# Wide attention's lead-in: six projection pieces in six banks, with a semaphore for each piece

**Trace summary.** One profiled execution on the slowest core, in us unless ns is written; L12 is line 12 of the kernel. 1 busy time (PEld: TensorE's weight loads), 2 busy tenths in 40 slices (PEclk: granted clock), 3 DMA queues, 4 the chain that ended last, 5 costly groups with the idle time before them and its releaser, 6 DMA issues. The chain is left out here.

```text
span 1897.9 us, 21581 instructions
## 1 busy us (share of the span) xinstructions
PE 1598.9 (84%) x7245; PEld 995.8 (52%) x7245; DVE 1209.1 (64%) x2558; ACT 914.6 (48%) x1633; POOL 429.1 (23%) x362
## 2 busy tenths in 40 slices
PE   4888699996999999987946996978798988699787
PEld 2443377772444444456833554866575755344443
DVE  4664699994566666646564555647786967666344
ACT  2566377782344444423322663335565756266422
POOL 2221233320000000003221322214243432322110
PEclk8899799997999999998766998778989989799879
DMA  6000111101222333300013000001010000300000
GB/s 203 17 1 1 67 34 45 34 1 34 67 67 67 76 77 78 70 1 4 1 45 67 1 1 7 1 15 64 12 45 23 23 1 1 67 1 1 1 1 11
DMA packets 28562, 63.13 MB, mean 33 GB/s; under 512 B 6667, under 2 KB 9125, under 8 KB 27941
## 3 DMA queue, kind: packets, MB, share of 16 engines
q1 hardware_dynamic: 28021, 60.59, 11.7%
q10 hardware_dynamic: 432, 1.18, 0.3%
HBM read 26.62 MB, written 0.52 MB: 14 GB/s over the span
## 5 line engine op out<-in xcount | busy, mean ns | idle before, releaser
L1132 DVE TENSOR_REDUCE neg_max<-bank 128x1 f32<-128x512 f32 (+3 forms) x384 | 216.0, 618 | 146.0 <-PE bank L1035 90.8
L1196 ACT ACTIVATE probs<-bank 128x512 f32<-128x512 f32 (+3 forms) x384 | 192.5, 544 | 119.8 <-PE bank L1066 76.8
L1710 PE MATMUL bank<-operands,KS 128*128 128x512 f32 x768 | 224.4, 402 | 12.8 <-DVE operands L1750 12.7
L1750 DVE TENSOR_TENSOR operands<-att_feat,operands 128x512 fp32r<-128x512 f32 x256 | 224.1, 875 | 0.5
L1760 DVE TENSOR_TENSOR att_feat<-att_feat,bank 128x512 f32<-128x512 f32 x256 | 175.2, 685 | 49.0 <-ACT att_feat L1734 39.2
L1693 PE MATMUL bank<-QM,KS 128*128 128x512 f32 x512 | 205.5, 405 | 0.0
L1035 PE MATMUL bank<-KS,QM 96*128 96x512 f32 (+3 forms) x384 | 163.4, 476 | 43.7 <-ACT KS L1186 36.7
L1018 POOL TENSOR_SCALAR KS<-att_feat,consts 96x512 fp32r<-96x512 f32 x72 | 111.3, 1560 | 297.5 <-PE bank L1066 153.0
L1710 PEld LDWEIGHTS bank<-operands,KS 128*128 128x128 f32 x768 | 140.4, 188 | 57.9 <-DVE operands L1750 29.1
L1066 PE MATMUL bank<-QM,KS 128*128 128x512 f32 (+3 forms) x384 | 148.9, 421 | 24.4 <-ACT QM L1177 22.1
L1722 ACT CAST operands<-att_feat 128x512 fp32r<-128x512 f32 x256 | 156.8, 613 | 9.7 <-DVE att_feat L1760 9.6
(11 more groups left out here) (300 smaller groups left out, 2850.1 us busy)
## 6 DMA issues: line engine op xcount, KB each, us to landing
probs<-in_experts SPq DMA_DIRECT2D x32, 512.0 KB, 3.4
KS<-operands SPq DMA_DIRECT2D x96, 128.0 KB, 2.4
att_feat<-operands SPq DMA_DIRECT2D x63, 128.0 KB, 3.1
sel<-operands SPq DMA_DIRECT2D x48, 128.0 KB, 2.4
QM<-operands SPq DMA_DIRECT2D x24, 128.0 KB, 2.4
gate_parts<-operands SPq DMA_DIRECT2D x24, 128.0 KB, 2.4
weights<-in_weights SPq DMA_DIRECT2D x1, 2560.0 KB, 16.5
weights<-in_weights SPq DMA_DIRECT2D x1, 1992.0 KB, 7.3
```

The source lines that it names most:

```text
L1132: ins = dve.tensor_reduce(o, bank[:, MX_BANKS[n % NX], 0:keys], X_AXIS, ALU.max, negate=True)
L1196: act.activation(probs[:, kt % 2, j, lo:S], bank[:, ST_BANKS[m % NS], lo:S], ACT.Exp, scale=scale).then_inc(*exp_done.up())
L1710: ins = pe.matmul(bank[:, 6 + hf, :], weight_part(n, w)[:, fs], h_part[:, m % 4, x, :].bitcast(F32R), start=False, stop=(n == first + expe ...
L1750: dve.tensor_tensor(h_part[:, i % 4, 1, :].bitcast(F32R), h_buf[:, i % 3, :], h_part[:, i % 4, 0, :], ALU.subtract).then_inc(*lo_ok.up())
```

**Timings so far.**

| | before |
|---|---|
| median of 3 runs | 1899.14 us (1895.84 to 1900.28) |
| the profiled execution: its own time, its span | 1899.66 us, 1897.9 us |
| mean granted TensorE clock | 0.904 |
| TensorE matmul busy | 1598.9 us (84%) |
| VectorE busy | 1209.1 us (64%) |
| ScalarE busy | 914.6 us (48%) |

**Computes.**

```python
def _L1_attn_ref(x, gamma, Wq, Wkv, W_bilinear, Wo):
    ...
    q = xn @ Wq
    kv = xn @ Wkv
    k, v = jnp.split(kv, 2, axis=-1)
    ...
    q = apply_rotary(q, cos, sin) * DHEAD ** (-0.5)
    k = apply_rotary(k, cos, sin)
    kt = jnp.einsum('bhnd,hde->bhne', k, W_bilinear)
    sim = jnp.einsum('bhid,bhjd->bhij', q, kt)
    attn = jax.nn.softmax(sim, axis=-1)
    out = jnp.einsum('bhij,bhjd->bhid', attn, v)
    out = out.transpose(0, 2, 1, 3).reshape(b, n, INNER)
    return out @ Wo
```

**Change tried.** In the lead-in each piece of units 0 and 1 has a bank of its own (banks 2 to 7). TensorE's order of pieces there becomes Q, KK, V, RQ, RK, BIL; ScalarE copies V ahead of the high parts; VectorE forms both cosine parts ahead of both rotations. Each piece has its own two semaphores, for done and for read. The first uses of banks 2 to 6 in `turn_maxima`, `scores` and `values` wait for unit 1's pieces to have been read. From unit 2 on all pieces use bank 7, in the order of before.

```diff
--- before.py
+++ after.py
@@ -617,11 +617,14 @@
         Q, RQ, KK, RK, BIL, V = range(6)
         PIECE_AT = {0: Q, 1: RQ, 2: KK, 3: RK, 5: BIL}
         MAXIMA_AT = {2: (0,), 3: (1, 2), 4: (3,), 5: (4, 5), 6: (6, 7)}
-        (proj_done, proj_read, cos_done, rot_done, hi_done, lo_done, m_clear, mx_done, mx_used, mp_done, mt_done,
+        (cos_done, rot_done, hi_done, lo_done, m_clear, mx_done, mx_used, mp_done, mt_done,
          m_ready, st_done, exp_done, pv_done, res_copied, att_done, inverted) = (signals(n) for n in (
-             "proj_done", "proj_read", "cos_done", "rot_done", "hi_done", "lo_done", "m_clear", "mx_done", "mx_used",
+             "cos_done", "rot_done", "hi_done", "lo_done", "m_clear", "mx_done", "mx_used",
              "mp_done", "mt_done", "m_ready", "st_done", "exp_done", "pv_done", "res_copied", "att_done",
              "inverted"))
+        proj_done, proj_read = ([signals(f"{n}{i}") for i in range(6)] for n in ("proj_done", "proj_read"))
+        ORDER = (Q, RQ, KK, RK, BIL, V)
+        FIRST_BANK = {Q: 2, RQ: 3, KK: 4, RK: 5, BIL: 6, V: PJ}
         op_loaded = [[signals(f"op_loaded{s}{j}") for j in range(2)] for s in range(2)]
         step_sig = signals("dve_step")
         part_buf = operands[:, :, :].rearrange("p n t -> p (n t)").rearrange("p (s n t) -> p s n t", s=2, n=4)
@@ -630,6 +633,10 @@
 
         def slot(u):
             return u % 2
+
+        def pj(u, piece):
+
+            return bank[:, FIRST_BANK[piece] if u < 2 else PJ, :]
 
         def raw(u, n):
             return (q_feat, k_feat)[n][:, slot(u) * HF:(slot(u) + 1) * HF]
@@ -674,20 +681,27 @@
                     p_, b = units[u]
                     c = slice(p_ * P, (p_ + 1) * P)
                     x = hat_feat[:, b * S:(b + 1) * S]
-                    if 6 * u + piece:
-                        pe.wait_ge(*proj_read.at(6 * u + piece))
+                    if u < 2:
+                        if u == 1:
+                            pe.wait_ge(*proj_read[piece].at(1))
+                    elif piece == Q:
+                        pe.wait_ge(*proj_read[V].at(u))
+                    else:
+                        pe.wait_ge(*proj_read[ORDER[ORDER.index(piece) - 1]].at(u + 1))
+                    if u < 2 and piece in (RQ, RK):
+                        pe.wait_ge(*proj_read[Q if piece == RQ else KK].at(u + 1))
                     if piece == BIL:
                         pe.wait_ge(*rot_done.at(2 * u + 2))
                     if piece == V:
                         for q in range(QT):
-                            ins = pe.matmul(bank[:, PJ, q * P:(q + 1) * P], x[:, q * P:(q + 1) * P],
+                            ins = pe.matmul(pj(u, V)[:, q * P:(q + 1) * P], x[:, q * P:(q + 1) * P],
                                             W("l1_wv", c.start, c.stop), start=True, stop=True)
                     else:
                         w, operand = {Q: (W("l1_wq", c.start, c.stop), x), KK: (W("l1_wk", c.start, c.stop), x),
                                       RQ: (K("rot"), raw(u, 0)), RK: (K("rot"), raw(u, 1)),
                                       BIL: (W("l1_bil", c.start, c.stop), raw(u, 1))}[piece]
-                        ins = pe.matmul(bank[:, PJ, :], w, operand, start=True, stop=True)
-                    ins.then_inc(*proj_done.up())
+                        ins = pe.matmul(pj(u, piece), w, operand, start=True, stop=True)
+                    ins.then_inc(*proj_done[piece].up())
 
                 def maxima(u, i):
                     j, q = divmod(i, QT)
@@ -705,6 +719,8 @@
 
                 def turn_maxima(u):
                     pe.wait_ge(*mp_done.at(u + 1))
+                    if u == 0:
+                        pe.wait_ge(*proj_read[BIL].at(2))
                     for q in range(QT):
                         ins = pe.transpose(bank[0:66, MISC, q * P:(q + 1) * P], max_wide[:, q, :], ident)
                     ins.then_inc(*mt_done.up())
@@ -714,6 +730,8 @@
                     m = u * NG + n
                     if n == 0:
                         pe.wait_ge(*m_ready.at(u + 1))
+                    if m < 2:
+                        pe.wait_ge(*proj_read[(Q, RQ)[m]].at(2))
                     if m >= 2:
                         pe.wait_ge(*exp_done.at(m - 1))
                     for ab in range(2):
@@ -724,6 +742,9 @@
                 def values(u, kt):
                     p_, b = units[u]
                     pe.wait_ge(*exp_done.at(u * NG + 2 * kt + 2))
+                    if kt == 0 and u == 0:
+                        pe.wait_ge(*proj_read[KK].at(2))
+                        pe.wait_ge(*proj_read[RK].at(2))
                     if kt == 0 and u >= 1:
                         pe.wait_ge(*res_copied.at(u))
                     for j in range(2):
@@ -737,7 +758,7 @@
                     ins.then_inc(*pv_done.up())
 
                 for u in range(2):
-                    for piece in range(6):
+                    for piece in (Q, KK, V, RQ, RK, BIL):
                         project(u, piece)
                 for i in range(NG):
                     maxima(0, i)
@@ -762,20 +783,20 @@
             def _(act):
                 def copy_piece(u, piece):
                     p_, b = units[u]
-                    act.wait_ge(*proj_done.at(6 * u + piece + 1))
+                    act.wait_ge(*proj_done[piece].at(u + 1))
                     if piece == V:
                         act.copy(values_of(u)[:, b * QT:(b + 1) * QT, :],
-                                 bank[:, PJ, :].rearrange("p (t n) -> p t n", n=P)).then_inc(*proj_read.up())
+                                 pj(u, V).rearrange("p (t n) -> p t n", n=P)).then_inc(*proj_read[V].up())
                     else:
-                        act.copy(raw(u, 0 if piece == Q else 1), bank[:, PJ, :]).then_inc(*proj_read.up())
+                        act.copy(raw(u, 0 if piece == Q else 1), pj(u, piece)).then_inc(*proj_read[piece].up())
 
                 def high(u, n):
                     if n == 0:
                         act.wait_ge(*rot_done.at(2 * u + 1))
                         act.copy(part(u, 0, 0).bitcast(F32R), raw(u, 0)).then_inc(*hi_done.up())
                     else:
-                        act.wait_ge(*proj_done.at(6 * u + BIL + 1))
-                        act.copy(part(u, 1, 0).bitcast(F32R), bank[:, PJ, :]).then_inc(*hi_done.up())
+                        act.wait_ge(*proj_done[BIL].at(u + 1))
+                        act.copy(part(u, 1, 0).bitcast(F32R), pj(u, BIL)).then_inc(*hi_done.up())
 
                 def maxima_rows(u):
                     act.wait_ge(*mt_done.at(u + 1))
@@ -801,9 +822,9 @@
                 for u in range(2):
                     copy_piece(u, Q)
                     copy_piece(u, KK)
+                    copy_piece(u, V)
                     high(u, 0)
                     high(u, 1)
-                    copy_piece(u, V)
                 maxima_rows(0)
                 for u in range(NU):
                     for n in range(NG):
@@ -828,16 +849,17 @@
                 step = steps(dve, step_sig)
 
                 def cosines(u, n):
-                    dve.wait_ge(*proj_read.at(6 * u + (Q, KK)[n] + 1))
+                    dve.wait_ge(*proj_read[(Q, KK)[n]].at(u + 1))
                     if u >= 1:
                         dve.wait_ge(*rot_done.at(2 * u + n - 1))
                     dve.tensor_tensor(cos_buf[:, n, :], raw(u, n), K("l1_cos"), ALU.mult).then_inc(*cos_done.up())
 
                 def rotate(u, n):
-                    dve.wait_ge(*proj_done.at(6 * u + (RQ, RK)[n] + 1))
-                    ins = dve.tensor_tensor(rot_buf[:, n, :], bank[:, PJ, :], K("l1_sin"), ALU.mult)
-                    ins.then_inc(*proj_read.up())
-                    dve.wait_ge(*proj_read.at(6 * u + (RQ, RK)[n] + 1))
+                    piece = (RQ, RK)[n]
+                    dve.wait_ge(*proj_done[piece].at(u + 1))
+                    dve.tensor_tensor(rot_buf[:, n, :], pj(u, piece), K("l1_sin"), ALU.mult
+                                      ).then_inc(*proj_read[piece].up())
+                    dve.wait_ge(*proj_read[piece].at(u + 1))
                     dve.wait_ge(*cos_done.at(2 * u + n + 1))
                     dve.tensor_tensor(raw(u, n), cos_buf[:, n, :], rot_buf[:, n, :], ALU.add).then_inc(*rot_done.up())
 
@@ -847,10 +869,10 @@
                         dve.tensor_tensor(part(u, 0, 1).bitcast(F32R), raw(u, 0), part(u, 0, 0), ALU.subtract
                                           ).then_inc(*lo_done.up())
                     else:
-                        dve.tensor_tensor(part(u, 1, 1).bitcast(F32R), bank[:, PJ, :], part(u, 1, 0), ALU.subtract
+                        dve.tensor_tensor(part(u, 1, 1).bitcast(F32R), pj(u, BIL), part(u, 1, 0), ALU.subtract
                                           ).then_inc(*lo_done.up())
                         dve.wait_ge(*lo_done.at(2 * u + 2))
-                        dve.sem_inc(*proj_read.up())
```

(3 more changed lines are left out.)

**Effect.** Run time went down by 0.81%.

The median fell from 1898.43 to 1881.42 us, by 17.0 us (ratio 0.9919, 95% interval 0.9891 to 0.9947). The profiled execution has a span of 1880.1 us, against 1897.9 before.

The account below looks back on a forecast made before the run. The prediction took a dependence chain of six projection pieces per unit through one bank to bound the lead-in; savings of 12.7 us at full clock or 7.2 at the fallen clock were taken as 11, giving 1888 us, range 1883.5 to 1894.

Parts of the forecast that it names:

- That the chain of the two units bounds the stage, and that a gain there reaches the end: Ahead of wide attention's steady loop: dependences on six projection pieces per unit bind for 29.78 us; gains should reach the end.
- the forecast's way to a slower kernel: In the TensorE-bound loop: a longer low-clock stretch costs over 11 us, time about 1904 us; chance of slower 0.03.
- That unit 1 brings the gain and unit 0 hardly any: Lead-in: unit 0's last split starts near 455.0 instead of 455.70; unit 1's first five pieces run without a stop.
- That a piece costs 1.1 us also when pieces run back to back: Lead-in: query, key and value pieces take 1.1 us each; unit 1's first five take 5.6 us at full clock.
- a mixture of 12.7 with unit 1 at full clock and 7.2 at half clock: Lead-in: saving 12.7 us at full clock, 7.2 if unit 1 runs at the fallen clock; 11 us taken.
- the full-clock term: Unit 1 of the lead-in at full clock: maxima start near 462.8, saving 12.7 us; held likelier than not.
- That the operands' transfers bind little: Ahead of the maxima: transfers start 0.7 us earlier; issue groups of about 1.8 us and landing of 2.4 end by 462.
- That one trace gives the length of the lead-in before: Lead-in of the kernel before: 29.78 us from first query piece to first maxima matmul, clock falling to 0.56 behind 458.

Follow-up runs that it names:

- the third kernel with extra matmuls: The kernel before plus matmuls on bank 0 ahead of each lead-in piece but the first, one bank and all waits kept: ratio 0.9942, 8.7 us faster.

**Why the prediction named the right mechanism and fell short.**

The forecast was 1888 us, 11 us faster, in a range of 1883.5 to 1894. The kernel got faster by 17.0 us (1898.43 to 1881.42; 15.7 when measured again), and the lead-in of wide attention is where it came from: the stretch from the first query matmul to the first maxima matmul fell from 29.78 to 14.64 us in the traces. Two causes stand behind it, and both were shown by runs. Taken in this order, the 15.1 us are 5.5 for the clock, 6.4 for the banks and 3.2 for the order of the pieces.

**Main cause one: the bank that each reader had to free.** In the kernel before, all pieces passed through one bank, and TensorE waited for a reader each time. At full clock (held there by extra matmuls that nothing reads) the lead-in took 24.30 us with one bank and the old order, 23.20 with one bank and the new order, 17.87 with six banks and the old order; with both parts of the change it took 14.64, without extra matmuls. These lengths are read from traces with the clock at 1.00 throughout. In each of them the pieces behind the extra matmuls still started on a reader's signal, so the extra matmuls held none up; with one bank and the old order, unit 0's values piece started 10.76 us behind the first query with them and without. The banks are worth 6.4 us, the order 1.1 by itself and 3.2 on top of the banks. New semaphores alone, with one bank and the old order, made no measurable difference (ratio 1.0005, 0.9979 to 1.0030).

**Main cause two: the clock that those waits cost.** Before the change the granted clock fell to 0.50 (1.2 GHz) in the lead-in and a piece went from 1.1 to 2.08 us. A window of unit 1 in the trace of before (length; busy time and count of PE, PEld, DVE, ACT, POOL; PEclk; DMA share; GB/s):

```profile
466.00:470.00 4.00, 2.07 (x2) 0.50 (x2) 1.93 (x3) 1.08 (x2) 0.00 (x0) 0.50 0.00 0
```

Extra matmuls in the waits of the unchanged chain kept it at 1.00; the lead-in fell from 29.78 to 24.30 us and the kernel got 8.7 us faster (ratio 0.9942, 0.9918 to 0.9965) by doing more. The change, which has fewer gaps, also held 1.00 to the end of the lead-in in both its traces. So did all three kernels with extra matmuls, while the clock fell in all three without them that kept the old order (the kernel before, new semaphores alone, six banks alone). In "Part 1: The HAM clock gate" of its page "TensorE: Matmul & The Clock Gate" the Trainium skill says that the clock follows how busy the array has lately been, and that a gated array runs at half rate. The traces agree: with the gaps open unit 1 ran at 0.50, after a unit 0 with the same gaps at 1.00, and with the gaps filled both ran at 1.00.

Point by point:

- *That the chain of the two units bounds the stage, and that a gain there reaches the end:* right. From the first query matmul to unit 1's transposes the kernel before took 59.7 us, the change 45.8, and the loop of unit 0 within it kept its length (21.78 and 21.80). So the forecast's way to a slower kernel, a longer stretch at low clock in the loop, did not come either.
- *That unit 1 brings the gain and unit 0 hardly any:* mostly right. The last split of unit 0's keys into high and low part started 8.32 us behind the first query matmul (450.04 - 441.72), not 9.3 as forecast; before it was 9.96. So unit 0 brought 1.6 of the 15.1 us.
- *That a piece costs 1.1 us also when pieces run back to back:* this step failed. 1.10 us is what one piece takes that nothing follows, as in the trace of before. In a row, pieces start 0.86 us apart (the rotations at 444.40 and 445.26), and the first maxima follow 0.58 us behind the start of the last bilinear piece, not 1.1. Five pieces in a row thus took about 1.1 us less in each unit than forecast, and the lead-in at full clock, sized at 17.1 us, measured 14.64: 2.4 us too few saved. "Part 2: What happens when you issue a matmul" of that page in the Trainium skill says why a stream costs less for each matmul than one alone: the drain of one overlaps the fill of the next. The traces agree: 1.10 us alone, 0.86 in a row.
- *That the gain would be 11 us, a mixture of 12.7 with unit 1 at full clock and 7.2 at half clock:* the mixture was mis-sized. The clock held in both traces of the change, so the full-clock term should have stood alone, at its true size of 15.1.
- *That the operands' transfers bind little:* nearly right. The first weight load of the maxima waited 0.31 us for a transfer, that of their second half 0.69. Together with a wait of 1.32 us for VectorE, still at unit 1's last split, and a clock that now fell among the maxima, neither of which the forecast had in its sum, this gave back 1.27 us (9.38 against 8.11).
- *That one trace gives the length of the lead-in before:* this failed too. A kernel with the same chain of waits, new only in its semaphores, had the clock at 0.50 from its first piece and took 35.53 us.

In sum, the 11 us forecast, plus 1.7 for the mixture, plus 2.4 for the price of a piece, less 1.3 given back in the maxima, make 13.9 us. The two traces of the change against that of before give as much, the medians 17.0 and 15.7. The profiled execution of the change also reached the stage 4.0 us earlier, but that is chance: in eight profiled executions the stage began between 441.7 and 446.4 us, 446.4 in the second one of the change. The remaining 2 to 3 us would follow if the kernel before often runs its lead-in nearer to 35.5 than to 29.8 us. The three kernels with extra matmuls point the same way, as their medians too gained more than their traces (8.7 us against 6.4, 17.8 against 14.0, 11.8 against 7.5). But how often it does was not measured, and the intervals (10 to 21 us for the first measurement) hold 13.9 as well. Chance could also make up the difference: outside the stretch from the first query to unit 1's transposes, where the work is the same, the eight traces took between 1832 and 1843 us. This stays open.

**What to carry to other kernels.**

Where a chain of small matmuls shares one bank with its readers, price its waits twice: once as the time that they take, and once by the granted clock in the windows behind them. A prologue with gaps can run at half clock, and how much of it does can change from one execution to the next, so one trace doesn't give its cost. When a change packs matmuls together, take their price from the spacing of starts in a dense stretch of the same trace (here 0.86 us), not from the duration of one that stands alone (1.10 us).

**What the runs showed of the hardware that was not expected.**

- Extra work made the kernel faster: matmuls that nothing reads, put into TensorE's waits, brought 8.7 us with the chain unchanged, and with six banks and the old order they brought as much as the new order did (17.8 us below the kernel before, against 17.0 and 15.7).
- The same chain of waits had its lead-in at two lengths, 29.78 and 35.53 us, and what differed was the moment at which the clock fell (behind 458 us, or at the first piece). The Trainium skill says in Part 1 of "TensorE: Matmul & The Clock Gate" that the moment of the clock's rise varies from run to run. The falls in these two traces lie some 12 us apart.
- Where the clock stayed at 1.00 through lead-in, maxima and loop, the first unit of the loop took 20.5 us (two of the kernels with extra matmuls). Where it fell on the way the unit took 21.8 to 21.9 us: in the change among the maxima (0.86), and in the third kernel with extra matmuls behind them (0.70), though its lead-in had been at 1.00 too.
